# Flamingo block on one core: keys projected ahead, rotations and roundings moved, identity products in TensorE's pauses

### What is the reference?

```python
x = x + tanh(g_xattn[0]) * attention16(layernorm(x), ctx)      # 16 heads of 8, weights Wq, Wk, Wv, Wo
x = x + tanh(g_ffn[0])   * ternary_ffn(layernorm(x))           # W1, W2 rounded to -1, 0, 1; relu between
x = x + tanh(g_xattn[1]) * perceiver8(ctx, layernorm(x))       # 8 heads of 64, see below
x = x + tanh(g_ffn[1])   * int8_linear(layernorm(x))           # tokens and weights rounded to 8 bits

def perceiver8(ctx, lat):
    xn, ln = layer_norm(ctx, gamma_x, beta_x), layer_norm(lat, gamma_l, beta_l)
    q = ln @ Wq * 64 ** -0.5
    k = concat(rope(xn @ Wk), ln @ Wk)                         # rotation by position, context keys only
    v = concat(xn @ Wv, ln @ Wv)
    return softmax(q @ k.T) @ v @ Wo
```

### Which lines change?

Between the attentions: the normalisation of the context (`xhat_c`) starts at chunk 2 of the last batch, and its last chunks go in pairs; the rounding of the 8-bit weight moves ahead of VectorE's wait for `kb`; the third `x_lo_c` moves ahead of the projection, and `K00` likewise; `K11` leaves the loop of the second feed-forward product; the rotations are dealt out anew, one of them inside the second norm while GpSimd takes the power; GpSimd's `gamma_c` moves behind the first norm. TensorE gets products of the identity with itself (`keep_busy`), whose results nothing reads. In the prologue the jobs `T0` to `K2` of batch 1 move in among the maxima of batch 0, and 40 and 20 identity products are put ahead of `T0` and `T2` of batch 0.

```diff
--- before.py
+++ after.py
@@ -55,6 +55,7 @@
 START_WAIT = [0, 0, 0, 3, 3, 3, 6, 6, 6, 7, 8, 9]
+XHAT_AT = {2: [0], 3: [1], 4: [2], 5: [3], 6: [4], 7: [5], 8: [6], 9: [7], 10: [8, 9], 11: [10, 11]}
 USES = [place[c] for c in range(NC) for place in (PRE, POST) if c in place]
...
 PIECES = 2 * G0 * NJ
@@ -385,7 +386,7 @@
                 tick(ins, name)
                 dve.wait_ge(vec, count[0])
-            def norm_tokens(k, src, name=None, twice=False):
+            def norm_tokens(k, src, name=None, twice=False, beside=None):
                 for t in range(T):
                     ins = dve.bn_stats(stats[0:112, t, :], src[:, t, :])
@@ -397,6 +398,8 @@
                 step(dve.tensor_scalar(var[0:112, 0:T], mv[0:112, :, 1], 1.0 + EPS if twice else 1.0,
                                        EPS * EPS if twice else EPS, ALU.mult, ALU.add), f"var{k}")
+                if beside:
+                    beside()
                 dve.wait_ge(rstd_ready, k + 1)
...
                     ins = dve.tensor_scalar(nrm[:, t, :], src[:, t, :], mv[0:112, t, 0:1], rstd[0:112, t:t + 1],
@@ -539,14 +542,14 @@
             dve.wait_ge(vec, at_vec["q_split"])
...
             copy_queries(batch_a_of(0))
-            maxima(batch_a_of(0), 0, 4)
+            maxima(batch_a_of(0), 0, 8)
             k_lo_a(batch_a_of(1), 0)
-            maxima(batch_a_of(0), 4, 4)
+            maxima(batch_a_of(0), 8, 3)
             k_lo_a(batch_a_of(1), 1)
-            maxima(batch_a_of(0), 8, 6)
+            maxima(batch_a_of(0), 11, 5)
             k_lo_a(batch_a_of(1), 2)
+            maxima(batch_a_of(0), 16, PIECES - 16)
             copy_queries(batch_a_of(1))
-            maxima(batch_a_of(0), 14, PIECES - 14)
             for n in range(B - 2):
...
                 normalise_a(batch_a_of(n))
@@ -570,20 +573,21 @@
             dve.wait_ge(row_in, 13 * SEG)
...
             step(dve.tensor_tensor(b_split[:, 1:2], cols[:, 8:9], b_split[:, 0:1], ALU.subtract), "b_split")
+            step(dve.tensor_reduce(sc3[:, 0:1], raw[:, 2, 0:D], AX.X, ALU.max, apply_absolute_value=True))
+            step(dve.tensor_scalar(sc3[:, 1:2], sc3[:, 0:1], 1e-8, None, ALU.max))
+            step(dve.tensor_scalar(sc3[:, 2:3], sc3[:, 1:2], 1.0 / 127.0, None, ALU.mult))
+            step(dve.reciprocal(sc3[:, 3:4], sc3[:, 2:3]))
+            round_clip(raw[:, 2, 0:D], sc3[:, 3:4], -128.0, 127.0)
+            step(dve.tensor_scalar(raw[:, 2, D:2 * D], ident[:], sc3[:, 2:3], None, ALU.mult))
             dve.wait_ge(pe_part, part["kb"])
...
             for w in range(2):
-                round_clip(raw[:, w, :], amax[:, 4 + w:5 + w], -1.0, 1.0)
+                round_clip(raw[:, w, :], amax[:, 4 + w:5 + w], -1.0, 1.0, (None, "wq")[w])
                 x_lo_c(Batch(0, 0), w)
-            step(dve.tensor_reduce(sc3[:, 0:1], raw[:, 2, 0:D], AX.X, ALU.max, apply_absolute_value=True))
-            step(dve.tensor_scalar(sc3[:, 1:2], sc3[:, 0:1], 1e-8, None, ALU.max))
-            step(dve.tensor_scalar(sc3[:, 2:3], sc3[:, 1:2], 1.0 / 127.0, None, ALU.mult))
-            step(dve.reciprocal(sc3[:, 3:4], sc3[:, 2:3]))
-            round_clip(raw[:, 2, 0:D], sc3[:, 3:4], -128.0, 127.0)
-            step(dve.tensor_scalar(raw[:, 2, D:2 * D], ident[:], sc3[:, 2:3], None, ALU.mult), "wq")
             normalise_a(batch_a_of(B - 1))
+            x_lo_c(Batch(0, 0), 2)
             def rotate_c(b, a, j):
@@ -618,28 +622,27 @@
             dve.wait_ge(pe_part, part["proj0"])
...
             norm_tokens(1, tok, "nrm1")
-            x_lo_c(first, 2)
+            dve.wait_ge(rope_in, 2 * SEG)
+            rotate_c(first, 0, 0)
             dve.wait_ge(pe_part, part["tok1"])
             step(dve.tensor_copy(nrm_t[:], banks[:, 5, 0:448]), "nrm_t1")
-            dve.wait_ge(rope_in, 2 * SEG)
-            for j in range(2):
-                rotate_c(first, 0, j)
+            rotate_c(first, 0, 1)
             bias_ahead(1, 2)
             rotate_c(first, 0, 2)
-            for j in range(2):
-                rotate_c(first, 1, j)
             dve.wait_ge(pe_part, part["ffn0"])
             residual(banks[:, 4, :], 2)
-            norm_tokens(2, tok, "nrm2", twice=True)
-            rotate_c(first, 1, 2)
+            norm_tokens(2, tok, "nrm2", twice=True, beside=lambda: rotate_c(first, 1, 0))
+            rotate_c(first, 1, 1)
             dve.wait_ge(pe_part, part["tok2"])
...
                  "nrm_t2")
+            rotate_c(first, 1, 2)
+            for j in range(2):
+                rotate_c(first, 2, j)
             step(dve.tensor_copy(lat_split[0], nrm_t[:]))
             step(dve.tensor_tensor(lat_split[1], nrm_t[:], lat_split[0], ALU.subtract), "lat_split")
-            for j in range(2):
-                rotate_c(first, 2, j)
             max_c(first, 0)
...
             for j in range(NJ):
@@ -966,10 +969,11 @@
                              ident[0:ROWS].rearrange("p (c x) -> p c x", c=2)[:, :, 0:Q]).then_inc(sel_done, 1)
...
             pool.wait_ge(sel_done, 2)
+            powers(1, T)
+            pool.wait_ge(vec, at_vec["nrm1"])
             gamma_c(first)
-            powers(1, T)
             powers(2, T)
...
             add_c(first, 1)
@@ -1188,7 +1192,11 @@
             first, second = batch_a_of(0), batch_a_of(1)
             pe.wait_ge(const_set, 3)
-            for use, (n, what) in enumerate(START[:13]):
+            for use, (n, what) in enumerate(START[:9]):
+                if use in (0, 2):
+                    for _ in range((40, 0, 20)[use]):
+                        pe.transpose(start_bank[2][:, 0:D], ident[:], ident[:])
                 if use == 1:
...
                 if use == 6:
@@ -1211,10 +1219,11 @@
                     pe.wait_ge(vec, at_vec["q_split"])
...
                     max_piece(first, k)
+                    for what in {3: ("T0",), 5: ("T1", "T2"), 7: ("K0",), 9: ("K1",), 13: ("K2",)}.get(k, ()):
+                        job(second, what, START.index((1, what)))
                 if g:
                     max_rows(first, g - 1, START.index((0, f"N{g - 1}")))
-                if g < 2:
-                    job(second, f"K{g + 1}", START.index((1, f"K{g + 1}")))
             max_rows(first, G0 - 1, len(START) - 1)
...
                 batch_a(batch_a_of(n))
@@ -1224,7 +1233,14 @@
+            def keep_busy(bank, n):
+                for _ in range(n):
+                    pe.transpose(banks[:, bank, 0:D], ident[:], ident[:])
             prep_c(first, "X2")
+            prep_c(first, "K00")
+            keep_busy(5, 14)
             pe.wait_ge(atm_done, B)
...
             for t in range(T):
@@ -1240,10 +1256,11 @@
             pe.transpose(misc[:, 0:D], raw[:, 2, 0:D], ident[:])
             pe.matmul(misc[:, D:2 * D], ones[:], raw[:, 2, D:2 * D], start=True, stop=True).then_inc(pe_part, 1)
-            for what in ("K00", "K01"):
-                prep_c(first, what)
+            prep_c(first, "K01")
+            keep_busy(5, 14)
             transpose_tokens(banks[:, 5, :], 1).then_inc(pe_part, 1)
             pe.wait_ge(turned, 4)
+            keep_busy(7, 8)
             pe.wait_ge(vec, at_vec["nrm_t1"])
...
                 pe.matmul(hid_bank[f][:, 0:448], w1t[:, f * D:(f + 1) * D], nrm_t[:],
@@ -1257,10 +1274,14 @@
                                    skip_group_check=True)
...
                     mm.then_inc(pe_part, 1)
-                elif f:
-                    prep_c(first, f"K1{f - 1}")
+                elif f == 1:
+                    prep_c(first, "K10")
+            prep_c(first, "K11")
+            keep_busy(5, 16)
             prep_c(first, "K12")
+            keep_busy(5, 8)
             transpose_tokens(banks[:, 5, :], 2).then_inc(pe_part, 1)
+            keep_busy(4, 8)
             pe.wait_ge(vec, at_vec["nrm_t2"])
...
             for a in range(NP1):
@@ -1268,6 +1289,7 @@
                           start=True, stop=True).then_inc(pe_part, 1)
...
                 prep_c(first, what)
+                keep_busy(5, 10)
             def latent_keys():
@@ -1474,10 +1496,10 @@
                     exp_a(b, c)
...
                     prepare(b, PRE.get(c), left)
-                    if not left:
-                        xhat_c(Batch(0, 0), [c])
-                        if c in (7, 11):
-                            x_c(Batch(0, 0), c // 4 - 1)
+                    for v in XHAT_AT.get(c, ()) if not left else ():
+                        xhat_c(Batch(0, 0), [v])
+                    if not left and c in (7, 11):
+                        x_c(Batch(0, 0), c // 4 - 1)
                 prepare(b, POST.get(NC - 1), left)
...
```

### Where does the old version spend its time?

The page is one execution under the profiler, slowest core; times in us unless marked ns, Lnnn a source line. Parts: engine busy times, 40 slices in busy tenths (PEclk is TensorE's granted clock), DMA queues, the critical chain, the costliest instruction groups (busy, mean ns, idle before and its releaser), DMA issues.

```text
span 652.4 us, 11097 instructions
## 1 busy us (share of the span) xinstructions
PE 566.0 (87%) x4197; PEld 355.6 (55%) x4197; DVE 465.4 (71%) x909; ACT 334.8 (51%) x655; POOL 367.9 (56%) x280
## 2 busy tenths in 40 slices
PE   4879999999999999778588989989898998989881
PEld 3426464655555454444245756667575765766651
DVE  4683889898889799785688768768586667763125
ACT  2514565555655555555156765655565665535400
POOL 5024655657566667651468767583957658494200
PEclk9957999999999999797799999989899998989986
DMA  3542513130404040112364544425343533332000
GB/s 115 128 114 50 145 61 74 47 86 34 107 14 120 11 108 1 48 31 76 84 154 97 143 96 111 120 56 142 94 102 89 143 95 70 77 91 48 1 0 14
DMA packets 20359, 52.16 MB, mean 80 GB/s; under 512 B 6152, under 2 KB 10057, under 8 KB 20243
## 3 DMA queue, kind: packets, MB, share of 16 engines
q1 hardware_dynamic: 19872, 51.33, 30.5%
q10 hardware_dynamic: 434, 0.13, 0.1%
HBM read 16.42 MB, written 0.23 MB: 26 GB/s over the span
## 4 chain that ended last, share of the span: by engine, by line
PE 58%; DVE 11%; issue 10%; POOL 7%; DMA 6%; SPq 4%; ACT 3%; POOLq 0%; DVEq 0%; ACTq 0%
PE banks L1332 10%; PE banks L1145 7%; PE banks L1105 6%; PE banks L1067 6%; PE banks L1318 6%; DMA ctx_nat<-in_ctx 5%; PE banks L1297 5%; POOL arena L916 4%; PE banks L1051 4%; SPq L722 4%; PE banks L1089 4%; DVE arena L597 3%; DVE arena L441 3%; PE banks L1048 3%; PE banks L1342 2%
## 5 line engine op out<-in xcount | busy, mean ns | idle before, releaser
L597 DVE SCALAR_TENSOR_TENSOR arena<-banks,arena 128x500 f32<-128x500 f32 x192 | 129.7, 732 | 46.5 <-POOL arena L916 22.4
L441 DVE TENSOR_REDUCE arena<-banks 112x1 f32<-112x500 f32 x192 | 123.9, 674 | 37.4 <-PE banks L1067 36.5
L916 POOL TENSOR_TENSOR arena<-arena 128x1500 f32<-128x1500 f32 x32 | 99.3, 3102 | 39.8 <-DMA arena<-arena 38.4
L870 POOL TENSOR_TENSOR arena<-arena 125x896 f32<-125x896 f32 x48 | 100.2, 2088 | 36.3 <-ACT arena L1462 34.9
L1546 ACT ACTIVATE arena<-banks 125x448 f32<-125x448 f32 (+1 forms) x112 | 57.8, 516 | 97.2 <-PE banks L1318 95.5
L1332 PE MATMUL banks<-arena 125*128 125x224 f32 x384 | 95.7, 363 | 0.9 <-DVE arena L615 0.9
L1462 ACT ACTIVATE arena<-banks 125x896 f32<-125x896 f32 x96 | 87.7, 913 | 11.0 <-PE banks L1089 10.3
L606 DVE TENSOR_REDUCE arena<-banks 120x2 f32<-120x1500 f32 (+1 forms) x32 | 56.9, 1778 | 32.7 <-PE banks L1297 26.4
L1067 PE MATMUL banks<-arena 96*112 96x500 f16 x192 | 74.5, 422 | 2.0 <-DVE arena L441 1.5
L1145 PE MATMUL banks<-arena,wk_hi 128*128 128x500 f16 x192 | 59.2, 390 | 17.1 <-DVE arena L597 14.3
L1318 PEld LDWEIGHTS banks<-ident,arena 120*125 120x125 f32 (+1 forms) x416 | 59.2, 188 | 24.8 <-issue 9.3
(11 more groups left out here) (183 smaller groups left out, 808.7 us busy)
## 6 DMA issues: line engine op xcount, KB each, us to landing
arena<-arena SPq DMA_DIRECT2D x128, 187.5 KB, 3.4
arena<-arena SPq DMA_DIRECT2D x96, 93.8 KB, 2.2
ctx_nat<-in_ctx SPq DMA_DIRECT2D x8, 672.0 KB
ctx_nat<-in_ctx SPq DMA_DIRECT2D x5, 750.0 KB
arena<-in_ctx SPq DMA_DIRECT2D x2, 750.0 KB
ctx_nat<-in_ctx SPq DMA_DIRECT2D x3, 250.0 KB
arena<-arena SPq DMA_DIRECT2D x2, 375.0 KB, 9.5
arena<-in_cos SPq DMA_DIRECT2D x1, 750.0 KB, 4.6
```

The source lines that it names most:

```text
L441: dve.tensor_reduce(max3[0:112, k // 3, k % 3:k % 3 + 1], bank[0:112, 0:NB], AX.X, ALU.max)\
L597: ins = dve.scalar_tensor_tensor(out=to, in0=bank, scalar=kb[:, a:a + 1], in1=table_j[:, cols_j], op0=ALU.add, op1=ALU.mult)
L870: pool.tensor_tensor(psum[0:KP], pt[0][0:KP] if k == 1 else psum[0:KP], pt[c % RING_P][0:KP], ALU.add).then_inc(pooled, 1)
L916: pool.tensor_tensor(kr[b.s][:, a, 0:S], kr[b.s][:, a, 0:S], us[a % 2], ALU.add)\
```

### How long did it take before?

| | |
|---|---|
| median time | 650.85 us |
| profiled execution | 654.19 us |
| its span | 652.4 us |
| TensorE busy | 566.0 us (87%) |
| VectorE busy | 465.4 us (71%) |
| ScalarE busy | 334.8 us (51%) |
| GpSimd busy | 367.9 us (56%) |
| mean granted TensorE clock | 0.938 |

### What was predicted before the run?

TensorE was taken to bound most of the span, with the change acting on two serial stretches. Prologue 3.6 us less and between the attentions 5.0 less gave 650.85 - 8.6 = 642.2 us, range 637 to 648.

### What happened to the run time?

Run time went down by 1.4%.

The changed kernel took 642.94 us (median of 4 runs, 641.47 to 645.5) beside 652.13 us for the kernel before (4 runs, 650.26 to 654.47); the ratio is 0.9856, with a 95% interval of 0.9812 to 0.9899. Timed again on a later occasion it took 647.22 us (7 runs) beside 651.23 us, ratio 0.9924 (0.9893 to 0.9955). So it is faster, by 4 to 9 us: the first figure lies close to the 642.2 us forecast, the second near the upper end of the range.

The account below looks back on a forecast made before the run.

Parts of the forecast that it names:

- the prologue: Stretch up to batch 0's first scores and maxima: 3.6 us less in all.
- the part between the attentions: From the last batch to the second attention's scores: 5.0 us less, net of delays.
- the moved jobs: Prologue: VectorE idle 3.85 us before the first maximum, mostly for batch 1's jobs; about 2.5 us go.
- key products at the fast rate: Prologue: six key products, warmed by identity products, take about 2.6 us instead of 4.98; 2.3 us saved.
- the exponential that no longer waits: Last batch: TensorE's 2.82 us wait for the second exponential, held by the context's normalisation; 1.5 us counted saved.
- the rounding moved into a wait: Between the attentions: rounding of the 8-bit weight moves into an earlier wait; 2.0 us less.
- hidden products at the fast rate: Between the attentions: hidden products, kept warm, take 2.5 us less than their 5.67 us.
- the freed order: Between the attentions: the earlier third x_lo and the moved K11 free about 1 us.
- products in the way: Between the attentions: identity products may hold up needed work by 0.5 us.
- the third rotation of pair 1 behind the query input: Second attention: its DMA, its add and the first scores come 1.5 us later.

### Why the prediction came out right, and which of its terms did not

The sum was 8.6 us saved, 642.2 us; measured were 9.2 us (642.94 us) and, on a second occasion, 4.0 us (647.22 us). The direction and the range hold. The way the sum was made up does not: the prologue was put too low (3.6 us forecast, 5.3 measured), the part between the attentions too high (5.0 us forecast, none at the medians), and the two errors partly cancelled. That 642.94 us lies so close to the forecast is luck.

**The main cause of the measured gain is the prologue.** With the prologue's part of the change alone (batch 1's jobs among the maxima, and 60 identity products) the kernel took 645.95 us, 5.3 us less than the kernel before, beside 647.22 us for the whole change in the same comparison; with the prologue alone put back, everything else changed, it took 651.42 us, a ratio of 0.9993 to before. Batch 1's turning and key jobs had stood ahead of batch 0's maxima in TensorE's list; among the maxima they let VectorE start the first one at 23.9 us instead of 28.2, with the identity products at 22.3, and the first scores came at 45.0 us instead of 50.25, all read from the traces.

**The prologue's terms.** The forecast was 3.6 us: 2.5 from the moved jobs, and a net 1.1 from key products at the fast rate, 2.3 saved less 1.2 that the identity products were to hold up. The mechanism of the first was right and its size too small: with all 148 identity products left out the first maximum still came 4.3 us earlier than before, by the new order. The second was made up of two wrong sizes, and its net holds as far as the runs tell: without the products the six key products took 4.17 us and not the 4.98 of the kernel before, with them 2.75; and they began at 13.6 us with the products and 13.9 without, so nothing was held up. The first maximum came 1.6 us earlier by the products. How much of that lasts hangs on the clock, which the forecast left out behind the first maximum: in the changed kernel's profile TensorE fell to the 1.2 GHz level at about 30.3 us, between two thinly spaced pieces of the maxima, VectorE then waited for it, and the first scores came at 44.95 us; in three executions of the same prologue in which the clock fell at 36.8 to 39.6 us they came at 43.4 to 43.6. With the 88 products between the attentions left out of both, the kernel took 647.79 us with the prologue's products and 649.68 us without them.

**The last batch.** Two terms, 1.5 us for the exponential that no longer waits and 2.0 us for the rounding moved into a wait, were to give 3.5 us; the stretch fell from 24.32 to 23.75 us, and it took 23.41 in the trace of the kernel with the prologue alone changed, so no gain is shown. The step that failed is the path: the forecast followed TensorE's wait, but with TensorE early VectorE's own list sets this stretch up to its copy of the key bias. That copy stood 12.25 us behind the normalisation of the batch before, 2.77 us of it a wait for TensorE, and stands 12.27 us behind it now, with no wait: 2.0 us of rounding fill the place, and a cast beside GpSimd's sums, which now start earlier, takes 1.12 us instead of 0.43. So the two terms spend the same idle time, and the 2.82 us that TensorE no longer waits for the exponential became 2.80 us of waiting for VectorE's split of the bias, which takes 1.73 us in both kernels. Behind the copy 2.05 us of rounding are gone, but that part fell only from 12.07 to 11.48 us; VectorE waits there 1.60 us for ScalarE instead of 0.66. That GpSimd's use of memory is what slows VectorE's cast and split is an inference from the overlap; no run took the partial sums away.

**The feed-forward stretch.** Forecast 2.5 us for hidden products at the fast rate, about 1 for the freed order, less 0.5 for products in the way; measured 4.9. The products' part was right: with the 88 products between the attentions left out the hidden products took 5.69 us instead of 3.27 and the stretch 2.5 us longer. The order gave 2.4 rather than 1, and in the changed kernel's trace the needed products of that stretch waited for VectorE, not for identity products.

**What was given back.** The forecast charged 1.5 us for the third rotation of pair 1 behind the query input. The mechanism was right, the size less than half: the traces show 2.05 us up to the first scores and 1.64 up to the second. The 2.05 us are the order itself: the DMA that swaps the rotated halves was issued 0.68 us ahead of the first query product and is issued 1.39 us behind it now. Missed were two followers of that rotation: TensorE idled 3.55 us and its clock fell to the 1.2 GHz level during the scores (2.13 instead of 1.49 us), and the split of the query input, also moved back, ran into GpSimd's add and took 3.45 us where it takes 0.38 alone. With the rotations alone moved forward again the two stretches took 8.23 and 9.51 us, with the split as well 8.26 and 9.11: the rotation made most of the loss, the split's place 0.4 us. With both the kernel took 640.21 us, 7.0 less than the changed kernel beside it, of which these stretches explain 3.7; the rest goes with a higher mean clock in four of its six runs (0.961 to 0.963, against at most 0.958).

The Trainium skill, in "Trainium Architecture — The Big Picture", section "What this means for kernel authors", says that on the engines' side of SBUF only the port pair shared by VectorE and GpSimd contends, and as an exclusive lock. This case's traces agree: the same cast takes 0.38 us with GpSimd idle and 3.45 us beside a GpSimd add of 3.34 us, ending just behind it. Not every VectorE operation pays: a reduction of the last batch (128x1024 elements) took 1.22 us beside a GpSimd sum in the changed kernel, and 1.22 us without one before.

**What stays open.** The traces give the part between the attentions a net gain of 1.6 us in the changed kernel, the medians none (645.95 us without it, 647.22 with it); runs of one kernel spread by 2 to 7 us, so its sign isn't settled. How the prologue's 5.3 us divide between the moved jobs and the products isn't settled either: no run has the moved jobs alone, and the kernel with all products left out, whose first scores came 5.5 us earlier in its trace, took only 1.6 us less than before at the median (649.68 against 651.23 us). Nor is it settled what makes the last batch take 22.8 us in one execution and 23.9 in another.

### What carries over to other kernels?

When a serial stretch is shortened, follow the moved operation to its last consumer: what was pushed behind the milestone that you watch (a rotation, a split) may set the next one. Work that one engine does ahead for later belongs among the pieces that pace another engine, not ahead of them: that alone started the first maximum 4.3 us earlier here. Two savings that fill the same idle time count once. Dummy products paid where eight real products followed at once (2.4 us on these); ahead of the prologue they brought about 1.7 us, less surely, since in half of the executions profiled the clock had fallen again by 31 us, long before the maxima ended.

### What was not expected of the hardware?

With the same prologue code the granted clock fell to 0.50 at about 30 us in one execution and at about 37 us in another (0.84 on the mean of 30 to 40 us), and over six such traces first scores came at 43.4 to 46.1 us, always later where the clock fell earlier than 31 us; so such falls may well make part of the spread of 2 to 7 us between runs of one kernel. A VectorE operation on one element per partition took 1.73 us, and a cast of 0.38 us took 3.45, each beside a GpSimd addition.
